# Edge features transposed by VectorE, and source numbers broadcast by DMA, in a graph network kernel

**Profile.** How to read it: one execution, slowest core, us unless ns; L and a number is a source line. 1 busy time by engine, 2 the same in 40 slices (tenths; PEclk the granted TensorE clock), 3 DMA queues, 4 the chain that set the end, 5 groups by cost and what they waited for, 6 DMA issues and landing times.

```text
span 1225.7 us, 23250 instructions
## 1 busy us (share of the span) xinstructions
PE 1113.7 (91%) x6607; PEld 739.4 (60%) x6607; DVE 697.3 (57%) x2394; ACT 743.1 (61%) x1423; POOL 462.2 (38%) x426
## 2 busy tenths in 40 slices
PE   3877998978998739999999999999988999999998
PEld 2544665755666416666666666666754666666665
DVE  9966777774666205655665565565552444444442
ACT  3456788856778815556556556555535666666664
POOL 3155666135566450655565565565340000000000
PEclk9989999988999959999999999999999999999999
DMA  8366777845674421343333333333437999999984
GB/s 272 123 205 219 226 227 224 293 144 175 201 231 160 165 47 23 57 73 55 58 47 55 59 47 55 56 49 52 83 57 186 270 274 273 273 273 274 273 266 149
DMA packets 252142, 191.52 MB, mean 156 GB/s; under 512 B 152370, under 2 KB 176858, under 8 KB 251919
## 3 DMA queue, kind: packets, MB, share of 16 engines
q1 hardware_dynamic: 213726, 145.36, 41.4%
q0 software_dynamic: 24208, 19.29, 9.9%
q10 hardware_dynamic: 14112, 25.70, 6.0%
HBM read 94.06 MB, written 96.20 MB: 155 GB/s over the span
## 4 chain that ended last, share of the span: by engine, by line
PE 79%; DVE 10%; issue 3%; another core or an unknown queue 3%; DMA 2%; ACT 1%; SPq 0%; POOL 0%; ACTq 0%; POOLq 0%; DVEq 0%
PE quad L1094 7%; PE bank L1108 7%; PE bank L1666 6%; PE quad L1100 5%; PE bank L1676 5%; PE quad L843 5%; PE bank L860 5%; PE bank L1740 4%; PE bank L1708 3%; PE quad L850 3%; PE bank L1741 3%; DVE stat L523 2%; PE quad L828 2%; PE bank L816 2%
## 5 line engine op out<-in xcount | busy, mean ns | idle before, releaser
L1320 POOL DMA_INDIRECT node_sums<-rowout,row_i x98 | 155.0, 1582 | 199.3 <-ACT rowout L1582 176.7
L1015 DVE TENSOR_TENSOR rowout<-bank,xin 128x512 f32<-128x512 f32 x98 | 67.8, 692 | 142.6 <-PE bank L1108 141.7
L860 PEld LDWEIGHTS bank<-wo_sb,s 128*128 128x128 f32 x720 | 95.7, 196 | 66.1 <-issue 66.1
L467 POOL DMA_INDIRECT edges_by_src<-pay,rank_i x98 | 97.3, 993 | 100.9 <-DVE rank_i L664 53.0
L467 POOL DMA_INDIRECT edges_by_low<-pay,rank_i x98 | 99.5, 1015 | 90.1 <-DVE rank_i L664 42.3
L1108 PEld LDWEIGHTS bank<-wo_sb,s 128*128 128x128 f32 x784 | 102.8, 191 | 47.8 <-issue 47.8
L1353 DVE SCALAR_TENSOR_TENSOR h<-bank,b_sb,hT 128x512 f32<-128x512 f32 (+1 forms) x75 | 55.5, 740 | 121.9 <-PE bank L1676 121.9
L860 PE MATMUL bank<-wo_sb,s 128*128 128x128 f32 x720 | 98.3, 281 | 18.9 <-ACT rowout L792 15.1
L652 DVE SCALAR_TENSOR_TENSOR picked<-bank,onehot 128x256 bf16<-128x256 f32 (+1 forms) x196 | 67.5, 388 | 80.0 <-PE bank L816 55.3
L753 ACT ACTIVATE xn<-xin,nbias,rnorm 128x128 f32<-128x128 f32 x216 | 104.1, 493 | 14.6 <-DVE nbias L574 14.6
L72 POOL DMA_INDIRECT yin<-node_h,er x98 | 95.0, 970 | 40.9 <-issue 29.3
(11 more groups left out here) (213 smaller groups left out, 2359.8 us busy)
## 6 DMA issues: line engine op xcount, KB each, us to landing
xin<-in_x_dram SPq DMA_DIRECT2D x196, 256.0 KB
node_h<-xn SPq DMA_DIRECT2D x98, 256.0 KB
out_dram<-rowout ACTq DMA_DIRECT2D x98, 256.0 KB
node_sums<-rowout SPq DMA_DIRECT2D x90, 256.0 KB
yin<-node_sums SPq DMA_DIRECT2D x53, 256.0 KB, 3.7
yin<-node_sums SPq DMA_DIRECT2D x180, 64.0 KB, 3.2
border_sums_by_tile<-border_sums SPq DMA_DIRECT2D x24, 256.0 KB, 2.0
node_sums<-zeros SPq DMA_DIRECT2D x8, 256.0 KB
```

Source lines behind the costliest of these rows:

```text
L467: nc.gpsimd.indirect_dma_start(out=ps.dram, out_offset=bass.IndirectOffsetOnAxis(ap=rank_i[:, t:t + 1], axis=0), in_=pay[:, t, :], in_offs ...
L860: last = nc.tensor.matmul(BANK_O[:, j * P:(j + 1) * P], s3[:, (k - 3) % 3, j * P:(j + 1) * P], wo_sb[:, m, :], start=True, stop=True)
L1320: nc.gpsimd.indirect_dma_start(out=ysum, out_offset=bass.IndirectOffsetOnAxis(ap=row_i[:, t % 2, j:j + 1], axis=0), in_=urow[:, t % 2, j, ...
```

**Starting point.**

- time, median of 3 runs: 1229.13 us (1228.07 to 1230.58)
- the profiled execution: 1227.61 us, span 1225.7 us
- TensorE matmul, busy in the span: 1113.7 us (91%)
- VectorE, ScalarE, GpSimd, busy: 57%, 61%, 38%
- chain that ended last: TensorE 79%, VectorE 10%, issue 3%, unknown queue 3%, DMA 2%

**Computes.**

```python
def _resmlp(x, w1, b1, w2, b2, wout):
    h = x + jnp.dot(_silu(jnp.dot(_silu(x), w1) + b1), w2) + b2
    return jnp.dot(_silu(h), wout)

h = jnp.maximum(_layernorm(x, axis=-1), 0.0)
# with x = h, rbf = edge_attr_32, pij = edge_attr_3, dij = edge_attr_5, idx_i = src, idx_j = dst:
gs = jnp.dot(rbf, w_rs)
gp = jnp.dot(rbf, w_rp)[:, None, :] * pij[:, :, None]
gd = jnp.dot(rbf, w_rd)[:, None, :] * dij[:, :, None]
xx = _resmlp(x, ... MLP 0)
xs, xp, xd = (_resmlp(x, ... MLP m)[idx_j] for m in (1, 2, 3))
s = xx + jax.ops.segment_sum(gs * xs, idx_i, num_segments=n)
p = jax.ops.segment_sum(gp * xp[:, None, :], idx_i, num_segments=n)
d = jax.ops.segment_sum(gd * xd[:, None, :], idx_i, num_segments=n)
pa, pb = jnp.split(jnp.dot(p, w_pp), 2, axis=-1)
da, db = jnp.split(jnp.dot(d, w_pd), 2, axis=-1)
y = s + (pa * pb).sum(-2) + (da * db).sum(-2)
out = x_before + _resmlp(y, ... MLP 4)
```

**Change tried.** VectorE transposes the features of a group in 32x32 squares out of a tile `rq`, whose DMA (one for each tile of edges) puts 32 edges on 32 partitions, four such squares side by side; TensorE's two transposes and ScalarE's two copies of their result are gone. A DMA from DRAM to DRAM packs the group's 512 source numbers to one row, another broadcasts that row to all partitions, and `same` is compared from it. The small matmuls with `pick_src` are gone.

```diff
-def load_group(eng, by_src, er, rb, nxt, s, k, TB, T, done, indices):
+def load_group(eng, by_src, er, rq, nxt, s, k, TB, T, done, indices):
-    eng.dma_start(er[:, s, 0:n, 0:C], rows[:, :, 0:C]).then_inc(indices, 16)
-    eng.dma_start(rb[:, s, 0:n, :], rows[:, :, C:W]).then_inc(done, 16)
+    eng.dma_start(er[:, s, 0:n, :], rows[:, :, 0:C]).then_inc(indices, 16)
+    for t in range(n):
+        tile = by_src[start + t * P:start + (t + 1) * P, :].rearrange("(q r) w -> r q w", r=Q)
+        eng.dma_start(rq[t * Q:(t + 1) * Q, s, :, :], tile).then_inc(done, 16)
...
 # SyncE
+        def load_src_row(k):
+            if k < G:
+                s, e = k % 2, tiles(k) * P
+                sp.wait_ge(src_packed, 16 * (k + 1))
+                if k >= 2:
+                    sp.wait_ge(same_done, k - 1)
+                sp.dma_start(srow[:, s, 0:e], src_row[0:1, k * BLOCK:k * BLOCK + e].to_broadcast([P, e])).then_inc(srow_in[s], 16)
+        def pack_src_row(k):
+            if k < G:
+                lo, e = k * BLOCK, tiles(k) * P
+                with nc.allow_non_contiguous_dma(reason="one word of each row"):
+                    sp.dma_start(src_row[0, lo:lo + e].rearrange("(a b) -> a b", a=16), by_src[lo:lo + e, 0:1].rearrange("(a b) w -> a (b w)", a=16),
+                                 allow_slow_non_contiguous=True).then_inc(src_packed, 16)
+        pack_src_row(0)
...
             load(k + 2)
+            if k == 0:
+                load_src_row(0)
+                pack_src_row(1)
+            load_src_row(k + 1)
+            pack_src_row(k + 2)
...
 # VectorE
+        def features_T(k):
+            if k < G:
+                q, s = k % 2, k % U
+                if k == 0:
+                    dve.wait_ge(first_index_in, 16)
+                dve.wait_ge(rows_in[s], rows_there(k))
+                if k >= 2:
+                    dve.wait_ge(seg_ps, k - 1)
+                    dve.wait_ge(g_ps, k - 1)
+                nc.vector.transpose(eR[:, q, :].rearrange("p (q r) -> p q r", r=Q), rq[:, s, :, W - Q:W])
+                nc.vector.transpose(eA[:, q, :].rearrange("p (q r) -> p q r", r=Q), rq[:, s, :, 0:Q]).then_inc(quads_T, 1)
...
-                dve.wait_ge(seg_ps, t + 1)
+                dve.wait_ge(srow_in[t % 2], 16 * (t // 2 + 1))
...
-                nc.vector.tensor_tensor(same[:, 0:n, :], quad[:, 0:n, 2 * P:3 * P], src.unsqueeze(2).to_broadcast([P, n, P]),
-                                        ALU.is_equal).then_inc(same_done, 1)
+                nc.vector.tensor_tensor(same[:, 0:n, :], srow[:, t % 2, 0:n * P].rearrange("p (t e) -> p t e", t=n),
+                                        src.unsqueeze(2).to_broadcast([P, n, P]), ALU.is_equal).then_inc(same_done, 1)
+                dve.wait_ge(seg_ps, t + 1)
...
             take_h(k + 1)
+            features_T(k + 1)
             message(k, 2)
...
 # ScalarE
-                act.wait_ge(eT_ps, k + 1)
+                act.wait_ge(quads_T, k + 1)
...
-                nc.scalar.copy(eR[:, q, :], BANK_A[:, P:2 * P])
-                nc.scalar.copy(eA[:, q, :], BANK_A[:, 0:P])
-                nc.scalar.activation(ePD[:, q, 0, :], BANK_A[:, 0:P], ACT.Identity, scale=p_rows[:, 0:1])
+                nc.scalar.activation(ePD[:, q, 0, :], eA[:, q, :], ACT.Identity, scale=p_rows[:, 0:1])
...
 # TensorE
-                nc.tensor.transpose(BANK_A[:, 0:P], er[:, s, :, :].rearrange("p t c -> p (t c)"), ident[:, :])
-                nc.tensor.transpose(BANK_A[:, P:2 * P], rb[:, s, :, :].rearrange("p t c -> p (t c)"), ident[:, :]).then_inc(eT_ps, 1)
...
-                pe.wait_ge(eT_done, k + 1)
+                pe.wait_ge(quads_T, k + 1)
                 pe.wait_ge(hT_done, k + 1)
...
+                pe.wait_ge(eT_done, t + 1)
...
-                for j in range(tiles(t)):
-                    rows = slice(j * Q, (j + 1) * Q)
-                    last = nc.tensor.matmul(quad[:, j, 2 * P:3 * P], pick_src[rows, :], eA[rows, q, :], start=False, stop=True, skip_group_check=True)
```

More of the change, by code:

```diff
@@ L54, in run_steps @@
         body(Step(0, c, unroll, total))
-def load_group(eng, by_src, er, rb, nxt, s, k, TB, T, done, indices):
-    P, W = er.shape[0], by_src.shape[1]
-    C = W - rb.shape[3]
+def load_group(eng, by_src, er, rq, nxt, s, k, TB, T, done, indices):
+    P, C, Q = er.shape[0], er.shape[3], er.shape[0] // TB
     start, n = k * TB * P, min(TB, T - k * TB)
     rows = by_src[start:start + n * P, :].rearrange("(t p) w -> p t w", p=P)
-    eng.dma_start(er[:, s, 0:n, 0:C], rows[:, :, 0:C]).then_inc(indices, 16)
-    eng.dma_start(rb[:, s, 0:n, :], rows[:, :, C:W]).then_inc(done, 16)
+    eng.dma_start(er[:, s, 0:n, :], rows[:, :, 0:C]).then_inc(indices, 16)
+    for t in range(n):
+        tile = by_src[start + t * P:start + (t + 1) * P, :].rearrange("(q r) w -> r q w", r=Q)
+        eng.dma_start(rq[t * Q:(t + 1) * Q, s, :, :], tile).then_inc(done, 16)
     eng.dma_start(nxt[:, s, 0:n], by_src[start + 1:start + n * P + 1, 0:1].rearrange("(t p) w -> p (t w)", p=P),
@@ L157, in gnn_kernel @@
         row_4 = sb("row_in_group", [P, 1])
-        pick_src = sb("pick_src", [P, P])
         w1_sb = sb("w1_sb", [P, NMLP, F])
@@ L184, in gnn_kernel @@
         U = 4
-        er = sb("er", [P, U, TB, Q])
-        rb = sb("rb", [P, U, TB, NRBF])
+        er = sb("er", [P, U, TB, C_RBF])
+        rq = sb("rq", [P, U, P // Q, W])
         nxt = sb("nxt", [P, U, TB])
@@ L190, in rows_there @@
         def rows_there(k):
-            return 48 * (k // U + 1) - (0 if k % U else 16)
+            each = 16 * (TB + 2)
+            short = 16 * (TB - (T - k * TB)) if k == G - 1 and T - k * TB < TB else 0
+            return each * (k // U + 1) - (0 if k % U else 16) - short
         gathered = [sem(f"gathered{i}") for i in range(U)]
@@ L449, in sync @@
                     for g in (0, 1):
-                        load_group(sp, by_src, er, rb, nxt, g, g, TB, T, rows_in[g], rows_in[g] if g else first_index_in)
+                        load_group(sp, by_src, er, rq, nxt, g, g, TB, T, rows_in[g], rows_in[g] if g else first_index_in)
             def gpsimd(pool):
@@ L486, in gpsimd @@
                 nc.gpsimd.memset(padrow[:, :, :], 0.0)
-                nc.gpsimd.memset(base[:, 0:1], 0.0)
-                nc.gpsimd.memset(er[:, :, :, :], 0.0).then_inc(s_cst, 1)
+                nc.gpsimd.memset(base[:, 0:1], 0.0).then_inc(s_cst, 1)
                 pool.wait_ge(s_cst, 3)
@@ L732, in vector @@
                         dve.wait_ge(s_dve, 5)
-                        nc.vector.tensor_scalar(pick_src[:, :], zeros[:, 0:P], row_4[:, 0:1], None, ALU.is_equal)
                         nc.vector.tensor_scalar(p_rows[:, :], row_4[:, :], float(C_D), None, ALU.is_lt)
@@ L1160, in edge_phase @@
     htab, by_src, ysum, psum, quad, sb = (env[n] for n in ("htab", "by_src", "ysum", "psum", "quad", "sb"))
-    ident, trash_by_side, trash_by_tile, p_rows, d_rows, pick_src = (
-        env[n] for n in ("ident", "trash_by_side", "trash_by_tile", "p_rows", "d_rows", "pick_src"))
+    ident, trash_by_side, trash_by_tile, p_rows, d_rows = (
+        env[n] for n in ("ident", "trash_by_side", "trash_by_tile", "p_rows", "d_rows"))
     w1_sb, w2_sb, wo_sb, b1_sb, b2_sb, wr_sb, wpp_sb, wpd_sb = (
@@ L1165, in edge_phase @@
     wait_stored, node_stored, node_made, node_drained = (env[n] for n in ("wait_stored", "node_stored", "node_made", "node_drained"))
-    er, rb, nxt, rows_in, first_index_in, rows_there, x_in, U = (
-        env[n] for n in ("er", "rb", "nxt", "rows_in", "first_index_in", "rows_there", "gathered", "U"))
+    er, rq, nxt, rows_in, first_index_in, rows_there, x_in, U = (
+        env[n] for n in ("er", "rq", "nxt", "rows_in", "first_index_in", "rows_there", "gathered", "U"))
     xg, s1, s2, s3, urow = (env[n] for n in ("yin", "s1", "s2", "s3", "rowout"))
@@ L1188, in edge_phase @@
     same = sb("same", [P, TB, P])
+    srow = sb("src_in_every_row", [P, 2, BLOCK])
     gram = sb("gram", [P, TB, 2, P])
@@ L1214, in edge_phase @@
     bsum = nc.dram_tensor("border_sums_by_tile", [G * TB, Q // SIDES, SIDES, 4 * F], fp32, kind="Internal").ap()
+    src_row = nc.dram_tensor("edge_src_row", [1, T * P], fp32, kind="Internal").ap()
     ssum = nc.dram_tensor("border_s_sums_by_tile", [G * TB, Q, F], fp32, kind="Internal").ap()
@@ L1227, in edge_phase @@
     items_early, items_late, keys_in, item_added = (sem(s) for s in ("items_early", "items_late", "keys_in", "item_added"))
-    xT_done, hT_done, s1_done, eT_ps, eT_done = (sem(s) for s in ("xT_done", "hT_done", "s1_done", "eT_in_psum", "eT_done"))
+    xT_done, hT_done, s1_done, eT_done = (sem(s) for s in ("xT_done", "hT_done", "s1_done", "eT_done"))
     a_done, s2_done, b_done, h2_done, s3_done, g_ps, gate_done, o_done, msg_done = (
@@ L1235, in edge_phase @@
                          "sum_done", "u_in_psum", "u_done", "row_steps", "rows_done"))
+    quads_T, src_packed = sem("edge_features_T"), sem("src_packed")
```

(30 more changed lines are left out.)

**Effect.** The edit saved 1.5% of the run time.

The changed kernel takes 1211.27 us (median; 1205.48 to 1215.87), against 1229.5 us before, measured beside it: a ratio of 0.9846, 95% interval 0.9821 to 0.9871. The profiled execution is longer than all of these: 1216.05 us, span 1214.2 us.

What follows compares the result with a forecast made beforehand. TensorE was taken to bound the edge stage. From 1229.1 us, 11 us saved in the groups and 1 us added at the entry gave 1219 us, with 1213 to 1226 in 8 cases of 10.

Steps and rivals of the forecast that it cites:

- TensorE bounds the edge stage and every matmul taken out shortens it: Edge stage: removing TensorE's feature transposes and source-number matmuls saves 0.44 to 0.55 us a group, 10.8 to 13.5 us overall.
- VectorE's two transposes fit into its idle time: Each group, before the message: two transposes of 0.2 us, at most 0.3 each, fit barely into 0.71 us idle.
- The extra transfers hide in the groups: Edge stage: DMA share is 0.34 and the packed row is requested a group or more ahead, so no cost.
- The entry to the edge stage gets 1 us longer: Entry: more transfers stand ahead of the border keys, for which VectorE waits until 453.47 us; 1 us charged.
- The named danger: Groups: small transfers or slow transposes delay message or gathered rows; TensorE waits 0.6 us more than saved; about 1235; slower: 0.07.

**Why the prediction was right in the groups and wrong at the entry.**

- **TensorE bounds the edge stage and every matmul taken out shortens it: right.** 0.44 to 0.55 us a group were forecast, 11 us in all; 0.22 + 0.23 us a group were measured, and the 24 groups between the first and the last feature products took 413.9 us in place of 424.4. The matmuls that spread the source numbers gave 0.23 and not 0.33 us, for the reason forecast: from the start of the feature products to the next matmul it was 0.54 us where narrow ones followed, and is 0.64 where full-width ones do. The transposes by VectorE alone give 4.9 us of it, the packed row alone 5.7.
- **VectorE's two transposes fit into its idle time: right, the size a little short.** 0.2 us each were estimated; the records show 0.30 and 0.27 us, and 0.42 us from the first one's start to the message. TensorE stays busy for 428.33 of 430 us. The Trainium skill, page "VectorE: DVE Perf Modes", section "The three transpose paths", says that VectorE transposes separate blocks of 32 x 32 and gives 311 ns for 128 x 128 in bf16; the 0.27 to 0.30 us of this trace, in fp32, lie close to it. The layout of `rq`, with a tile's squares side by side, is what makes such blocks enough here.
- **The extra transfers hide in the groups: right.** The DMA share of the stage went from 0.34 to 0.63 and no wait came of it: no engine waited for a transfer from 480 to 880 us.
- **The entry to the edge stage gets 1 us longer: wrong, and the cause of the miss.** It got 6.8 us shorter in the two traces (42.7 to 35.9 us from the first load of edge rows to the first feature products). The step that failed took VectorE's wait until 453.47 us before the change for a wait for the border keys' transfers. The keys were there at 444.70, when TensorE transposed them; the row's releaser was "remote", no DMA. ScalarE's copy of the gates (the products of edge attributes and weights) stood until 453.43 as well, 8.7 us after the recorded end of its matmuls: a hole. What both lacked was TensorE's signal.
- **What the hole was, and why it went.** GpSimd issued 16 gathers of node rows, those of four groups, back to back until 450.70, and the signals came 2.7 us after the last. No transfer of instructions ran in the hole (the profile has none from 443 to 479 us), so nothing points to code being loaded. In the kernel before, holding back the gathers of groups 2 and 3, with nothing else changed, removed that hole and took the time from 1229.08 to 1223.26 us. In the changed kernel, SyncE waits for the packed row of source numbers between the loads of groups 2 and 3; their rows land late, and the gathers pause by themselves for 5.72 and 12.32 us. Loading those rows first let the gathers run on, brought the hole back (10.67 us of idle time ahead of the gates) and took the time from 1211.27 to 1216.34 us.
- **The named danger came in part.** Extra small transfers were to make gathered rows late. At the entry they did: 14.8 us from the first load to the row transposes, against 9.7. It is the packed row that does it: with the row alone it was 16.00 us, with VectorE's transposes alone 9.47, and in the changed kernel with the row put behind the loads of groups 2 and 3 it was 9.55. It cost less than the hole that vanished. The 1235 us given for this danger do not follow from its own term: 0.6 us more than is saved, in 24.5 groups, is 14.7 us and gives some 1244.

So of the 18.2 us, 10.5 are TensorE work taken out of the groups, 5 to 7 are the hole at the entry, a side effect of the order of the transfers, and the 1 to 3 that are left can be scatter of the node stage.

Still open is how GpSimd's gathers keep TensorE's signals back. The recorded end of a matmul alone does not say when it was done: the Trainium skill, page "Perfetto Trace Analysis", section "Summary: the profiler window per engine type", says that the end of a TensorE instruction in the profile is estimated, and here the recorded end and the signal lie 8.7 us apart. But VectorE used the result of a later matmul (recorded from 446.66 to 447.84) at 454.72, 1.3 us after the first signal that came late. The two full-size matmuls between the gates and this use, of two instructions each, take 0.86 us each in the groups at the full clock, 1.7 us together; so TensorE had not stood still until the signal, which speaks for signals that came late. Gathers alone do not do it: earlier signals came at once during the same gathers (443.21 us, after a matmul recorded until 443.18), and in all five holes of this study the first late signal is that of the gates. What these narrow matmuls have to do with it was not tried, nor whether gathers that are spread singly over the groups would leave no hole at all.

**What to carry to other kernels.**

Where TensorE fills a stage, price a change by the distance between the starts of the neighbours of what goes, and multiply by the groups; that held within a few per cent. Read the ends of a stage apart from its steady part, and do not give a wait to the likeliest neighbour: a releaser "remote" with a second engine released at the same moment asks for a common cause. When a change moves loads, look at what else starts earlier or later with them, here a burst of gathers on another engine.

**What the runs showed of the hardware.**

- While GpSimd issued 16 indirect gathers without a pause, TensorE's signals from the gates on reached ScalarE and VectorE 8.7 to 9.8 us after the recorded ends. In three kernels they came at the same distance from the end of the last gather: 450.70 to 453.43, 453.81 to 456.53 and 448.96 to 451.67 us, 2.7 us each. With bursts of eight it was 463.78 to 465.43 and 462.18 to 463.85, 1.7 us. With a burst of four (452.08 to 456.80, in the changed kernel) the signal of the gates came during the burst, 0.95 us after the recorded end.
- Idle time can cost a second time. With the loads first and the gathers held, TensorE was idle for 3.61 us in the second group and was granted 0.82 of its clock (a mix of its two levels, 1.2 and 2.4 GHz) over the next 19 us: 0.50 in the first 5 us, 0.82 in the next 5, and the full clock then. With the gathers held in the kernel before, it was idle for 2.22 us at the same place and kept the full clock.
- Packing 512 words of 4 bytes in DRAM looks free in the steady groups and is not at the entry: issued at 439.40 and 448.02 us, the first two packed rows let SyncE go on at 447.63 and 458.17 only, so the last load of group 2 was issued at 444.02 and the first of group 3 at 459.06.
